# Attention's later parts one batch nearer to the products, and another order at the end

### Which function is being tuned?

```python
x = x + xattn(layernorm(x), ctx, ctx)       # x, ctx: 16 x 256 x 256, 4 heads of 64
x = x + ffn(layernorm(x))                   # weights 256 <-> 768

def xattn(q, k, v):      # per batch and head, causal
    log_D = (cs - cs.T, lower triangle) + ig.T           # cs: cumsum of log_sigmoid(fg)
    m = max(log_D, axis=-1)
    C = (q @ k.T / 8) * exp(log_D - m)
    norm = max(abs(sum(C)), exp(-m))
    h = (C / (norm + 1e-6)) @ v
    return (h - mean(h)) * rsqrt(var(h) + 1e-5) * scale  # per head

def ffn(x):              # act_qdq: 16 bits, one scale from the maximum of the whole tensor
    x = act_qdq(x)
    up, gate = act_qdq(x @ w_up.T), act_qdq(x @ w_gate.T)
    return act_qdq(act_qdq(gate * qdq(sigmoid(gate))) * up) @ w_down.T
```

### What was edited?

On VectorE the products of a batch come first in its step, and the normaliser, now of the batch just before, after them. All later parts lag by one batch less; ScalarE and GpSimd follow. TensorE turns batch b - 1 back (both times) ahead of the weighted sum of batch b. ScalarE makes the next batch's low decays and copies transposes out ahead of the squares. After the last products the remaining parts stand in another order, the maxima of batches 10 to 13 are one instruction, and the shifts of the last four batches take one instruction each in place of two.

```diff
--- before.py
+++ after.py
@@ -596,18 +596,16 @@
             for b in range(BATCH):
                 if b + 1 < BATCH:
                     v_differences(b + 1)
+                if b >= 2:
+                    residual(b - 2)
+                if b >= 1:
+                    gain(b - 1)
                 if b >= 3:
-                    residual(b - 3)
-                if b >= 2:
-                    gain(b - 2)
-                if b >= 4:
-                    rstd2(b - 4)
-            residual(BATCH - 3)
-            gain(BATCH - 2)
-            rstd2(BATCH - 4)
+                    rstd2(b - 3)
+            rstd2(BATCH - 3)
             gain(BATCH - 1)
-            for n in range(BATCH - 3, BATCH):
-                rstd2(n)
+            rstd2(BATCH - 2)
+            rstd2(BATCH - 1)
 
             def gated(c, j):
                 pool.wait_ge(sigq_ready, c * FP + (j + 1))
@@ -750,26 +748,28 @@
 
             decays_low(0)
             decays_high(0)
-            for b in range(BATCH):
-                if b >= 2:
-                    squares(b - 2)
-                if b + 1 < BATCH:
-                    decays_low(b + 1)
-                if b >= 6:
-                    evac_xnt(b - 6)
+            for b in range(BATCH - 1):
+                decays_low(b + 1)
                 if b >= 5:
-                    norm2(b - 5)
+                    evac_xnt(b - 5)
+                if b >= 1:
+                    squares(b - 1)
+                if b >= 4:
+                    norm2(b - 4)
                 evac_o(b)
-                if b + 1 < BATCH:
-                    decays_high(b + 1)
+                decays_high(b + 1)
             squares(BATCH - 2)
             norm2(BATCH - 5)
-            evac_xnt(BATCH - 6)
+            evac_o(BATCH - 1)
             squares(BATCH - 1)
-            for n in range(BATCH - 4, BATCH):
+            norm2(BATCH - 4)
+            norm2(BATCH - 3)
+            for n in range(BATCH - 6, BATCH - 2):
+                evac_xnt(n)
+            for n in range(BATCH - 2, BATCH):
                 norm2(n)
-                evac_xnt(n - 1)
-            evac_xnt(BATCH - 1)
+            for n in range(BATCH - 2, BATCH):
+                evac_xnt(n)
 
 
             def quant_x(c):
@@ -969,10 +969,10 @@
             for r in range(3, 9):
                 transpose_weights(r)
 
-            def weighted_sum(n, v):
-                s = v % 2
+            def weighted_sum(n):
+                s = n % 2
                 pe.wait_ge(v_ready, n + 1)
-                if due(n - 1):
+                if n >= 2:
                     pe.wait_ge(ot_ready, n - 1)
                 pe.wait_ge(c_ready, 2 * n + 2)
                 for hp in range(NH // 2):
@@ -986,30 +986,34 @@
                                              start=(key_half == 0), stop=(key_half == 1))
                 last.then_inc(pv_done, 1)
 
-            def turn_back(n, v):
-
-                s = v % 2
+            def of_half(n, hp, half):
+                return o_t[n % 2][:, hp * SEQ + half * P:hp * SEQ + (half + 1) * P]
+
+            def turn_back(n):
+
                 pe.wait_ge(ot_ready, n + 1)
-                if due(n):
+                if n >= 1:
                     pe.wait_ge(n_ready, n)
                     pe.wait_ge(sq_ready, n)
-                o = lambda hp, half: o_t[s][:, hp * SEQ + half * P:hp * SEQ + (half + 1) * P]
                 for half in range(HALVES):
                     for hp in range(NH // 2):
-                        last = pe.matmul(bank[1 + half][:, hp * 2 * VC:(hp + 1) * 2 * VC], o(hp, half), turn[:, :], start=True, stop=True)
+                        last = pe.matmul(bank[1 + half][:, hp * 2 * VC:(hp + 1) * 2 * VC], of_half(n, hp, half), turn[:, :], start=True, stop=True)
                 last.then_inc(turned, 1)
-                if due(n - 1):
+
+            def turn_scale(n):
+
+                if n >= 2:
                     pe.wait_ge(y_ready, n - 1)
                 for half in range(HALVES):
                     for hp in range(NH // 2):
-                        last = pe.matmul(bank[3 + s][:, half * HID + hp * P:half * HID + (hp + 1) * P], o(hp, half),
+                        last = pe.matmul(bank[3 + n % 2][:, half * HID + hp * P:half * HID + (hp + 1) * P], of_half(n, hp, half),
                                          turn_scaled[:, hp * P:(hp + 1) * P], start=True, stop=True)
                 last.then_inc(turned_scaled, 1)
 
-            def xn_transposes(n, v):
-                s = v % 2
+            def xn_transposes(n):
+                s = n % 2
                 pe.wait_ge(xn_ready, n + 1)
-                if due(n - 1):
+                if n >= 2:
                     pe.wait_ge(xnt_ready, n - 1)
                 for k in range(KT):
                     for half in range(HALVES):
@@ -1017,16 +1021,19 @@
                                             xn[s][:, half * HID + k * P:half * HID + (k + 1) * P], ident[:, :])
                 last.then_inc(xnt_psum, 1)
 
-            def step3(b, u):
-                lagging(weighted_sum, 0, b, u)
-                lagging(turn_back, 1, b, u)
-                lagging(xn_transposes, 5, b, u)
-
             pe.wait_ge(turn_step, 9)
-            over_batches(pe, step3, 0, 2)
-            turn_back(BATCH - 1, 3)
-            for n in range(BATCH - 5, BATCH):
-                xn_transposes(n, n % UNROLL)
+            for b in range(BATCH):
+                if b >= 1:
+                    turn_back(b - 1)
+                    turn_scale(b - 1)
+                weighted_sum(b)
+                if 4 <= b < BATCH - 1:
+                    xn_transposes(b - 4)
+            turn_back(BATCH - 1)
+            xn_transposes(BATCH - 5)
+            turn_scale(BATCH - 1)
+            for n in range(BATCH - 4, BATCH):
+                xn_transposes(n)
 
             def project(parts, sem_name, evac_name):
 
@@ -1300,53 +1307,51 @@
 
                 s = n % 2
                 dve.wait_ge(rstd2_ready, n + 1)
-                for half in range(HALVES):
-                    last = dve.tensor_scalar(shift[:, s, half:half + 1], mean_var[:, s, half, 0:1], rstd[:, s, half, 0:1], -1.0,
-                                             ALU.mult, ALU.mult)
+                if n < BATCH - 4:
+                    for half in range(HALVES):
+                        last = dve.tensor_scalar(shift[:, s, half:half + 1], mean_var[:, s, half, 0:1], rstd[:, s, half, 0:1], -1.0,
+                                                 ALU.mult, ALU.mult)
+                else:
+                    last = dve.scalar_tensor_tensor(shift[:, s, :], mean_var[:, s, :, 0], -1.0, rstd[:, s, :, 0], ALU.mult, ALU.mult)
                 last.then_inc(shift_ready, 1)
 
-            def max_xn(n):
-                dve.wait_ge(xnt_ready, n + 1)
-                dve.tensor_reduce(xmax[:, n:n + 1], scores_of(n, 0, 512), AX.X, ALU.max, apply_absolute_value=True).then_inc(xmax_ready, 1)
+            def max_xn(n, count=1):
+
+                dve.wait_ge(xnt_ready, n + count)
+                first = scores_of(n, 0, count * SCORES)
+                dve.tensor_reduce(xmax[:, n:n + count], first.rearrange("p (b n) -> p b n", b=count)[:, :, 0:512], AX.X, ALU.max,
+                                  apply_absolute_value=True).then_inc(xmax_ready, 1)
 
             for b in range(BATCH):
-                if b >= 2:
-                    normaliser(b - 2)
                 products(b, 0)
                 products(b, 1)
-                if b >= 5:
-                    shift2(b - 5)
+                if b >= 1:
+                    normaliser(b - 1)
+                if b >= 4:
+                    shift2(b - 4)
+                if b >= 2:
+                    head_scale(b - 2)
+                if b >= 1:
+                    head_squares(b - 1)
                 if b >= 3:
-                    head_scale(b - 3)
-                if b >= 2:
-                    head_squares(b - 2)
-                if b >= 4:
-                    stats2(b - 4)
-                if b >= 6:
-                    max_xn(b - 6)
-
-            normaliser(BATCH - 2)
-            shift2(BATCH - 5)
-            head_scale(BATCH - 3)
-            head_squares(BATCH - 2)
-            stats2(BATCH - 4)
+                    stats2(b - 3)
+                if 5 <= b < BATCH - 1:
+                    max_xn(b - 5)
+
+            stats2(BATCH - 3)
             normaliser(BATCH - 1)
+            head_squares(BATCH - 1)
+            shift2(BATCH - 4)
+            shift2(BATCH - 3)
             head_scale(BATCH - 2)
             last_residual(BATCH - 2)
-            max_xn(BATCH - 6)
-            head_squares(BATCH - 1)
-            stats2(BATCH - 3)
-            shift2(BATCH - 4)
             stats2(BATCH - 2)
-            max_xn(BATCH - 5)
-            shift2(BATCH - 3)
             head_scale(BATCH - 1)
             last_residual(BATCH - 1)
             stats2(BATCH - 1)
             shift2(BATCH - 2)
-            max_xn(BATCH - 4)
-            max_xn(BATCH - 3)
```

(3 more changed lines are left out.)

### What did one profiled run look like?

How to read it: one execution, slowest core, us unless ns; L and a number is a source line. 1 busy time by engine, 2 the same in 40 slices (tenths; PEclk the granted TensorE clock), 3 DMA queues, 4 the chain that set the end, 5 groups by cost and what they waited for, 6 DMA issues and landing times.

```text
span 464.8 us, 7071 instructions
## 1 busy us (share of the span) xinstructions
PE 319.5 (69%) x2236; PEld 209.3 (45%) x2236; DVE 347.9 (75%) x661; ACT 308.6 (66%) x445; POOL 216.1 (46%) x223
## 2 busy tenths in 40 slices
PE   2977973767777723899999999996000000899996
PEld 1765652556666622344444433332000000788885
DVE  5999666479999875456565599999969888674742
ACT  1776657779999735264643999999399994543410
POOL 5778640389999860000000477777748872000000
PEclk9999987899999975799999999999555555799999
DMA  8870042456666111000000044301407002052422
GB/s 316 331 296 0 2 126 107 135 163 217 197 193 184 46 46 45 1 0 0 0 0 0 1 203 203 136 1 62 208 0 271 0 0 83 7 177 98 166 105 90
DMA packets 13320, 49.01 MB, mean 105 GB/s; under 512 B 1584, under 2 KB 3312, under 8 KB 11760
## 3 DMA queue, kind: packets, MB, share of 16 engines
q1 hardware_dynamic: 13296, 48.73, 29.3%
HBM read 33.98 MB, written 14.75 MB: 105 GB/s over the span
## 4 chain that ended last, share of the span: by engine, by line
PE 35%; DVE 30%; ACT 17%; issue 12%; POOL 2%; DMA 1%; DVEq 1%; SPq 0%; ACTq 0%
PE psum L1041 16%; PE psum L1074 14%; ACT arena L805 5%; ACT arena L831 4%; DVE umax L1391 4%; DVE gsmax L1416 3%; DVE arena L1262 2%; PE psum L983 2%; DVE wg_area L1421 2%; DVE arena L1274 2%; DVE bn_raw L1288 2%; ACT arena L810 2%; ACT wg_area L817 1%; DVE xmax L1310 1%; DVE arena L1136 1%
## 5 line engine op out<-in xcount | busy, mean ns | idle before, releaser
L615 POOL TENSOR_TENSOR arena<-arena,wg_area 128x1024 int32 x24 | 56.7, 2364 | 102.4 <-DVE wg_area L1421 102.4
L1041 PE MATMUL psum<-arena,wu_parts 128*128 (+1 forms) x288 | 65.9, 380 | 4.3 <-ACT arena L802 3.5
L1074 PE MATMUL psum<-wd_parts,arena 128*128 128x256 f16 x576 | 64.6, 276 | 4.4 <-DVE arena L1534 4.4
L1041 PE MATMUL psum<-arena,wg_area 128*128 (+1 forms) x288 | 64.3, 387 | 3.3 <-DVE arena L1376 3.3
L1074 PEld LDWEIGHTS psum<-wd_parts,arena 128*128 128x128 f16 x576 | 57.1, 99 | 12.0 <-issue 4.7
L868 PE MATMUL psum<-ident,red 128*128 128x128 f32 x6 | 2.5, 410 | 70.5 <-DVE red L1354 54.0
L1384 DVE TENSOR_REDUCE gmax<-arena (+1 forms) x24 | 29.3, 1220 | 27.7 <-ACT arena L789 27.7
L789 ACT ACTIVATE arena<-psum 128x1024 f32 (+1 forms) x24 | 24.6, 1024 | 33.4 <-PE psum L1041 33.4
L983 PE MATMUL psum<-arena 128*64 128x256 f32 (+1 forms) x256 | 26.9, 356 | 28.1 <-DVE arena L1262 28.1
L1041 PEld LDWEIGHTS psum<-arena,wu_parts 128*128 128x128 f16 x288 | 26.9, 97 | 42.7 <-ACT arena L802 9.2
L1041 PEld LDWEIGHTS psum<-arena,wg_area 128*128 128x128 f16 x288 | 28.6, 99 | 38.9 <-issue 6.3
(11 more groups left out here) (155 smaller groups left out, 755.1 us busy)
## 6 DMA issues: line engine op xcount, KB each, us to landing
arena<-running_max SPq DMA_DIRECT2D x16, 512.0 KB, 4.2
up_spill<-arena SPq DMA_DIRECT2D x4, 1536.0 KB, 5.0
arena<-up_spill SPq DMA_DIRECT2D x4, 1536.0 KB, 6.6
arena<-x SPq DMA_DIRECT2D x8, 512.0 KB, 6.0
arena<-ctx_t SPq DMA_DIRECT2D x4, 1024.0 KB, 7.8
arena<-ctx_nat SPq DMA_DIRECT2D x16, 256.0 KB, 4.2
x_spill<-arena SPq DMA_DIRECT2D x8, 512.0 KB, 5.2
arena<-x_spill SPq DMA_DIRECT2D x8, 512.0 KB, 4.1
```

Of the source, the lines that this page charges most:

```text
L615: pool.tensor_tensor(int_pair(c, j), int_pair(c, j), sigq[j], ALU.mult).then_inc(gs_ready, 1)
L1041: last = pe.matmul(bank[ft][:, :], parts[:, wp, k, ft * P:(ft + 1) * P], chunk_xq(c, xp, k), start=(n == 0 and k == 0), stop=(n == 2 and k ...
L1074: last = pe.matmul(bank[t][:, 0:HID], o_parts[v][:, o:o + P], wd_parts[:, wp, k, :], start=(q == 0 and k == 0), stop=(q == 2 and k == FT - 1))
```

### How long did it take before?

| | |
|---|---|
| Median of 3 runs | 467.7 us (466.2 to 468.62) |
| Profiled execution | 466.51 us, its span 464.8 us |
| Busy over the span | PE 69%, DVE 75%, ACT 66%, POOL 46% |
| The products (L1262) | 32 instructions, 29.4 us busy in all |
| Gate projection (L1041) | starts at 187.41 us |

### What was expected?

VectorE was taken to set the pace in attention, busy 32.95 of 34 us, with the drain wholly on the path. From 467.7 us, 9 for the drain and 2 for the loop gave 456.7 us, range 452.8 to 461.5.

### Did it help?

New time over old: 0.9909, so faster.

The changed kernel takes 463.24 us (462.99 to 464.13, 5 runs) and the kernel before 467.7 (466.2 to 468.62, 5 runs); the ratio to the kernel before is 0.9909, interval 0.9886 to 0.9933. The forecast of 456.7 us, with 452.8 to 461.5, was too low by 6.5 us: faster, as forecast, but by 4.5 us in place of 11.

A forecast was written before the change was run, and what follows sets the result against it.

The forecast's parts named there:

- The end: After attention's last products: the drain to the last maximum falls from 25.7 us to 16 to 17, a gain of 9.
- The work taken into the loop: Attention loop on VectorE: 3.5 us of followers move in from the drain, with VectorE's total work unchanged.
- The loop's end: Attention loop: with products first, 5 to 6 us of VectorE idling go and the last products end about 2 us earlier.
- The rival named in the forecast: Attention loop: squares awaiting the later normaliser stall ScalarE 1.5 us in 13 batches, about 476 us; chance of slower 0.03.

### Why was the prediction wrong?

**The main cause.** The kernel gained 4.5 us in place of 11. The end of attention got 8.8 us shorter, but the loop ahead of it 5.6 us longer, since GpSimd's small instructions are held while VectorE's products read two tensors from SBUF, and the new order sets them side by side. GpSimd was busy 224.1 us in place of 216.1 with the same work, and a batch took 5.66 us in place of 5.33. With the products replaced by equally long instructions that read one input, GpSimd fell to 214.3 us, a batch to 5.24 us, and the kernel to 454.78 us from 463.24. These replacements write next to nothing, but the writing isn't what holds GpSimd: beside VectorE's head scaling, which reads its large input from PSUM and writes 128x512 to SBUF, the variance on GpSimd took 0.20 us, as alone.

**The end: right.** The forecast was 16 to 17 us after the last products, from 25.7, with 14 us of VectorE work left in it. Measured: 16.9 us and 13.91 us of work. With the new order of the end alone, behind the old loop, it took 21.5 us: the order is worth 4.2 us, and the nearer lags, with TensorE's order, the other 4.6.

**The work taken into the loop: right.** VectorE's busy time stayed at 347.9 us, and 4.1 us of work went into the loop where 3.5 were forecast.

**The loop's end: this step failed.** The forecast was that 5 to 6 us of VectorE's idling would go and the last products end 2 us earlier, at about 155.7 us. They ended at 163.3. The wait ahead of the normaliser did go, 8.5 us down to 0.3, but the idling in the loop as a whole went up, from 15.3 us to 16.8: 6.1 us of it was now a wait for the second norm's power and 1.6 for the gain, both on GpSimd. The forecast followed how the chain from products to squares fits on ScalarE, and its sum for the loop had no term for GpSimd, which was busy 31.64 of 34 us before. With one input in the products the idling fell to 10.2 us and the loop did end at 155.7 us, so the step's sum was right for instructions that aren't held.

**Where the 5.6 us arose.** By the start of batch 6's products the kernel was already 3.6 us behind (110.51 us, before 106.89); nine steps later 5.6. In the first batches VectorE's step is still short, and the products meet the floor, the variance and the gain. In the changed kernel:

```profile
97.29 1.20 POOL L582 TENSOR_TENSOR head_var<-sumsq,floor_w 128x8 f32<-128x8 f32 x1
98.57 1.97 POOL L584 TENSOR_TENSOR head_gain<-head_var,minus_half 128x8 f32<-128x8 f32 x1
```

beside products that start at 97.22 us, where the two mostly take 0.20 and 1.64. In the steady loop it is the second norm's power alone, 1.21 us in place of 0.77, and the shift waits 0.31 us for it in each batch.

How much of the loop is the hold, and how much the new order by itself, is read from the kernel with one-input products. From batch 2's products to batch 6's the changed kernel took 25.8 us, that one 21.6 and the kernel before 20.0; over the nine batches behind, 51.0, 47.2 and 49.0. So the hold cost 4.2 and 3.8 us, 8.0 together. The growth of the wait for decays, from 2.8 to 4.8 us, isn't its doing: it was 4.6 with one input too, so it comes with the new order in the first batches.

**Why it kept on.** In each steady batch GpSimd's residual starts 0.08 us behind the end of VectorE's head scaling, and its power 3.40 us behind the residual's start; VectorE's second product starts 3.46 us behind the end of the same head scaling. Both are timed from one instruction, so the power always comes 0.02 us after the start of the second product, is held, and the shift and with it the next head scaling wait. An instruction of 0.2 us more on VectorE ahead of the products broke this: the power got in 0.17 us ahead of the second product, took 0.81 us, and a batch fell to 5.45 us, which is the 5.24 of the one-input kernel and the 0.2 added. The same instruction in the kernel before, where VectorE paces, lengthened a batch by 0.2 us, to 5.53. In the kernel before, the normaliser stood between the head scaling and the next products, and the second product started 0.13 us behind the power; that its new place is what brought the two together is read from the timelines and wasn't tested alone.

The length of the hold can be read too. In the kernel before and the one with the added instruction, a power that starts within a batch's first product ends 0.55 to 0.56 us behind that product's end, whether 0.20 us of it are left or 0.57. In the changed kernel it starts 0.02 us behind the start of the second, with 0.66 us of that one left, and ends 0.55 us behind its end. So the power waits for the end of one product, of the first or of the second, by the side of the second's start on which it begins.

The Trainium skill, on the page SBUF — State Buffer, section Who interferes with whom, says that a VectorE instruction with two SBUF inputs contends with a GpSimd instruction that reads SBUF. The trace agrees for the pairs here: the power took 0.77 us ahead of a product, 1.21 just behind its start, 0.70 beside an instruction with one input. Of VectorE's two-port modes the same section says that whichever engine issues first has the shared ports for its whole instruction. GpSimd's power doesn't behave so towards the products: the second product took 0.68 us, as long as ever, while the power of 0.81 us that had started ahead of it was still going.

**The rival named in the forecast didn't come.** It was ScalarE, stalled by the late normaliser. The squares waited 0.19 us per batch. Without the second norm's power on GpSimd, and nothing changed on ScalarE, a batch took 5.26 us, and the kernel 458.2.

**What stays open.** With one input a batch took 5.24 us, below the 5.33 of the kernel before, in which the power is held for less than 0.1 us in most batches; no run says which part of VectorE's step those 0.09 us belong to. The gate projection starts 3.1 us earlier and the medians differ by 4.5; the kernel before ranged from 466.2 to 468.62 us, and the profiled executions differ by 3.5. The nearer lags by themselves (463.24 beside 464.14 us for the new end alone) bring nothing that these runs can measure.

### What carries over to other kernels?

When a change moves instructions of one engine in time, write down which instructions of VectorE with two SBUF inputs will stand beside GpSimd's; a small GpSimd instruction that starts behind such a VectorE instruction can be held for nearly the whole length of the latter (0.20 became 1.20 us here, beside a product of 1.22). Compare an engine's busy time before and after for the same work: 8 us more on GpSimd pointed at the cause before any experiment ran. Where a second engine is nearly as full as the one that paces the loop (GpSimd 31.64 of 34 us, VectorE 32.95), give it a term in the forecast of a reordering, and set what the loop may lose against what the end saves: 5.6 us against 8.8 here.

### What did the runs show of the hardware?

More work can make a loop shorter: 0.2 us more on VectorE in each batch took 0.21 us off it, since GpSimd's power started ahead of a product and not behind it.

The hold goes both ways. The normaliser's second VectorE instruction, two inputs in SBUF and 128x8, mostly takes 0.17 us; started 0.37 us into GpSimd's value differences, in the first batch of the changed kernel, it lasted as long as they did:

```profile
82.38 1.03 POOL L573 TENSOR_TENSOR arena<-arena 128x504 f32<-128x504 f32 x1 [4.46 <-DVE arena L1269]
82.75 0.68 DVE L1262 SCALAR_TENSOR_TENSOR floor_n<-floor_n,floor_nat 128x8 f32<-128x8 f32 x1
```

A gain ahead of the gate projection can come through only in part. In its first 5.7 us that projection had a mean granted clock between 0.50 and 0.77 in every kernel here, and not in the order in which they began it. Changed kernel, then the one without the second norm's power, in the same columns as TensorE's part of the stretches (bounds, length, PE busy, clock, DMA share, GB/s):

```profile
184.30:190.00 5.70, 5.70 (x19) 0.68 0.01 3
```

```profile
177.30:183.00 5.70, 5.70 (x14) 0.50 0.01 3
```

The second began its projection 7.0 us earlier and had a span only 5.3 us shorter. It ran 14 matmuls in its first 5.7 us, where the other had 19; at 0.22 us for each of the next ones these five are 1.1 us of the 1.7 lost, an estimate, and the rest wasn't traced. With one-input products the clock there was 0.65, and of 8.1 us 7.9 came through. A mean of 0.50 is the lower level, 1.2 GHz, all the while; 0.68 has part of the stretch at 2.4 GHz.
